# A vision-transformer tower on one core: products of the class key in four groups, one set of statistics in half of the slots, and the last batch routed in six banks

## The chip, the cores and the metric

The kernel runs on one core of a Trainium2 chip. The metric is device time in microseconds for one execution, lower is better. The engines are PE (matrix products into PSUM), DVE (vectors), ACT (exponentials and scaled copies), POOL (small vector work and indirect DMAs) and SP (DMA issue only); each works through its own queue in order and waits on semaphores.

## The reference

Eight images become 1025 tokens of 128 channels each. Two attention blocks with layer norms around them follow, then a mixture of 64 experts, of which each token takes two.

```python
h = concat(cls_tok, tok(x))                     # 8 x 1025 x 128
h = h + attn(_layernorm(h))                     # 8 heads of 16, biases
n = _layernorm(h)                               # input and residual of the block below
# block: 
x1 = layernorm(n, ln1_g, ln1_b)
n = n + softmax(q k / sqrt(16)) v @ wo          # 8 heads of 16
x2 = layernorm(n, ln2_g, ln2_b)
probs = softmax(x2 @ wr); gate_v, gate_i = top_k(probs, 2)
pos = cumsum(one_hot) - one_hot                 # place of the token in its expert, capacity C
y = gelu(buf @ w1 + b1) @ w2 + b2               # per expert, tokens scattered to buf[expert, pos]
out = h + (n + sum_k gate_k * y[expert_k, pos_k])
```

`n` is the layer norm of `h`, and `x1` is a layer norm of `n` once more.

## The kernel before

The attention runs in 16 slots, one for each batch and layer: slot n = 4 * pair + k works on two batches in turn. A slot has 64 steps: 8 heads of 8 chunks of 128 keys. In each step PE issues two products for the row maxima (`maxima`, L482; three heads ahead), two for the scores (`scores`, L499) and the products with the values of the step before (`values`, L509). DVE reduces the maxima (L917), ACT takes the exponentials (L845) into a ring of four buffers `pr`. Maxima and scores go through six banks `ps`, values through one bank `psV`.

Everything else that PE does in a slot goes through one more bank, `psX`, one product after the other: `turn` waits until the reader of the last product has freed it (`xfull` and `xfree`). These are per head the transposes of the row maxima (tm) and of the values (tv), and once a slot the output projection of the layer before (ct0, ct1, oc, o0, o1), the embedding (e0, e1), the transposes of the normalised tokens (nt0, nt1, and ntc for the class token), the projections q0, q1, k0, k1, qc, v0, v1, and the products of the class token (ck, cc, cq, pt, co, cf); in half of the slots also the routing (xa to posb). The class token's key with all queries, ck, is 16 small products (L551, L553).

The table `STEP` says in which step each engine does its part; the engines meet by semaphores only. In slots with k = 1 or 2 (called middle slots here; eight of 16) the first layer of a batch is finished (steps 2 to 9) and the second layer of the same batch prepared: statistics of `hb` on DVE (stat0a to c, L954), scale on POOL (`norm`, L1287 to L1303, with a power, L1300), normalising into `G` on ACT (norm0a to c in steps 13 to 15, L742), statistics of `G` (stat1a to c in 16 to 18), scale on POOL again, normalising into `N` on ACT (norm1a to c in 22, 23, 25), and from step 24 on the transposes of `N` and the projections (L543; ACT writes the high part qh or kh, DVE subtracts it from the bank for the low part, L1007). In slots with k = 3 or 0 a batch's second layer is finished, the next batch embedded and prepared, and one batch routed.

For each head the class token's share of the values is added apart: POOL makes `Ut` (L1338), DVE adds it to U and the class exponential to the denominator `den` (L936), and divides U by it (L946).

After slot 15 the last layer of the last batch is finished and routed through `psX` by the same functions with the slot `Outside(16)`: statistics, x2 (L1183), transposes (L610), logits (L617), maxima and indices (L1050 to L1063), one-hots (L1070), running sums on POOL (`running`, L1345 to L1349) and PE, position products on POOL (`ranks`, L1356), addresses, and the scatter of rows by 18 indirect DMAs (L1367). POOL's scatter of the batch before stands ahead of this on its queue. Then come the experts (L693 on).

## Time and profile before

| | us |
|---|---|
| median of 3 runs | 2698.5 (2691.1 to 2702.34) |
| profiled execution | 2688.88 |
| its span on the core | 2687.1 |
| attention, 114.0 to 2081.3 | 1967.3 |
| between attention and experts, to 2170.8 | 89.5 |
| experts, to 2651.9 | 481.1 |
| end, to 2687.1 | 35.2 |

Busy over the span: PE 86%, DVE 73%, ACT 60%, POOL 30%. Times in the rows are microseconds from the span's start unless they are marked ns; an idle time in brackets is that of the engine just before the instruction, with what ended it. PEclk is the granted clock of PE as a share of full speed.

### The profile page before, as it was taken

How to read it: one execution, taken by the hardware profiler on the slowest of the kernel's cores; microseconds unless marked ns; L12 is line 12 of the kernel's file. 1: busy time of each engine (PE TensorE's matmuls, PEld its weight loads, DVE VectorE, ACT ScalarE, POOL GpSimd, SP SyncE). 2: the span in 40 equal slices, each digit the busy share in tenths (PEclk: the TensorE clock that was granted, in tenths of full speed). 3: DMA queues.
4: the chain of work that ended last, by engine and by line, in shares of the span. 5: the costliest groups of instructions: out<-in, count | busy, mean ns of one | idle time of the engine just before them, and what ended most of it. 6: DMA issues, size and time to landing. Idle time of an engine off the chain costs nothing. (4 is left out here: it accounts for less than half of the span.)

```text
span 2687.1 us, 60087 instructions
## 1 busy us (share of the span) xinstructions
PE 2320.4 (86%) x17992; PEld 1258.4 (47%) x17992; DVE 1968.6 (73%) x4809; ACT 1617.2 (60%) x3289; POOL 812.5 (30%) x1230
## 2 busy tenths in 40 slices
PE   3879999988889999898999998989999269999992
PEld 2334333343434344343333343434333169999992
DVE  2768788888878787888788887878786236656555
ACT  1257777666677777676777666677778024344340
POOL 2032110316130112524110315230112545565562
PEclk9989999999999999999999999999899579999996
DMA  1344212121213112221202121302110234344446
GB/s 38 71 149 127 45 22 46 28 48 46 48 27 54 32 34 47 45 45 28 49 18 48 31 47 34 53 14 42 25 26 3 58 101 123 120 138 125 131 138 217
DMA packets 116566, 169.45 MB, mean 63 GB/s; under 512 B 32231, under 2 KB 68203, under 8 KB 116288
## 3 DMA queue, kind: packets, MB, share of 16 engines
q1 hardware_dynamic: 95488, 130.37, 21.0%
q0 software_dynamic: 20800, 35.68, 4.0%
q8 instruction: 138, 2.26, 0.4%
q14 instruction: 140, 1.15, 0.1%
HBM read 70.61 MB, written 60.99 MB: 49 GB/s over the span
## 5 line engine op out<-in xcount | busy, mean ns | idle before, releaser
L917 DVE TENSOR_REDUCE mxu<-ps 128x1 f32<-128x512 f32 x2048 | 1334.4, 682 | 336.7 <-PE ps L482 325.4
L845 ACT ACTIVATE pr<-ps 128x512 f32<-128x512 f32 x2048 | 1114.2, 594 | 384.7 <-PE ps L499 366.2
L482 PE MATMUL ps<-kst,qst 64*128 64x512 f32 x2048 | 817.6, 475 | 36.4 <-DVE mxu L917 11.8
L499 PE MATMUL ps<-qst,kst 64*128 64x512 f32 x2048 | 818.7, 469 | 17.6 <-ACT pr L845 17.4
L509 PE MATMUL psV<-pr,vt 128*32 128x256 f32 x8192 | 681.2, 405 | 6.2 <-ACT avs L754 3.9
L482 PEld LDWEIGHTS ps<-kst,qst 64*128 64x128 f32 x2048 | 336.1, 193 | 384.1 <-DVE mxu L917 276.0
L499 PEld LDWEIGHTS ps<-qst,kst 64*128 64x128 f32 x2048 | 334.1, 191 | 37.1 <-ACT pr L845 34.8
L509 PEld LDWEIGHTS psV<-pr,vt 128*32 128x32 f32 x8192 | 166.0, 110 | 367.1 <-issue 239.0
L1338 POOL TENSOR_TENSOR Ut<-vcb,pck 128x128 f32<-128x128 f32 x128 | 51.4, 409 | 852.4 <-ACT pck L738 841.9
L1423 POOL DMA_INDIRECT shares<-hb,oidx x256 | 256.8, 1003 | 82.6 <-issue 82.6
L711 PE MATMUL ps<-ctxT,pr 128*128 128x128 f32 x2048 | 240.7, 276 | 0.8 <-DMA ctxT<-in_w 0.4
L711 PEld LDWEIGHTS ps<-ctxT,pr 128*128 128x128 f32 x2048 | 235.5, 192 | 5.4 <-DMA ctxT<-in_w 2.7
L889 ACT ACT_TABLE_LOAD x32 | 41.1, 1283 | 296.1 <-PE ps L703 296.1
L1206 DVE CAST kh<-psX 128x512 fp32r<-128x512 f32 x64 | 44.0, 687 | 200.1 <-PE psX L693 200.0
L889 ACT ACTIVATE pr<-ps,b1t 128x512 f32<-128x512 f32 x256 | 156.8, 693 | 1.0
L1367 POOL DMA_INDIRECT slots_in<-x2w,sidx x144 | 140.8, 978 | 45.7 <-issue 45.7
L701 PE MATMUL ps<-kh,qh 128*128 128x512 f32 x256 | 116.2, 454 | 5.0 <-DVE ql L1212 4.1
L702 PE MATMUL ps<-kh,ql 128*128 128x512 f32 x256 | 102.7, 401 | 0.0
L703 PE MATMUL ps<-kl,qh 128*128 128x512 f32 x256 | 102.4, 400 | 0.0
L1287 POOL TENSOR_TENSOR sm<-st 128x9 f32<-128x9 f32 x32 | 6.8, 212 | 313.5 <-DVE st L954 312.2
L701 PEld LDWEIGHTS ps<-kh,qh 128*128 128x128 f32 x256 | 79.6, 311 | 15.2 <-ACT pr L889 14.6
L1345 POOL TENSOR_TENSOR ohs<-oh 128x576 bf16<-128x576 f32 x8 | 11.3, 1412 | 237.9 <-DVE oh L1070 237.9
(231 smaller groups left out, 2628.1 us busy)
## 6 DMA issues: line engine op xcount, KB each, us to landing
slots_in<-zero POOLq DMA_DIRECT2D x64, 264.0 KB, 4.7
N<-slots_in SPq DMA_DIRECT2D x64, 264.0 KB
qst<-qh SPq DMA_DIRECT2D x256, 64.0 KB
kst<-kh SPq DMA_DIRECT2D x256, 64.0 KB
nT<-in_w SPq DMA_DIRECT2D x64, 256.0 KB, 2.8
ctxT<-in_w SPq DMA_DIRECT2D x64, 256.0 KB
shares<-zero POOLq DMA_DIRECT2D x36, 256.0 KB, 2.6
qst<-ql SPq DMA_DIRECT2D x128, 64.0 KB
```

Of the source, the lines that this page charges most:

```text
L482: pe_.matmul(ps[:, 3 + u % 3, :], qst[half, h // 2, c * P:(c + 1) * P], kst[half, h // 2, 512 * i:512 * i + 512], start=True, stop=True).t ...
L499: pe_.matmul(ps[:, u % 3, :], kst[half, h // 2, c * P:(c + 1) * P], qst[half, h // 2, 512 * i:512 * i + 512], start=True, stop=True).then_ ...
L509: mm = pe_.matmul(psV[32 * j:32 * j + 32, 0:256], vt[:, w, c, h, :], pr[:, t % 4, 256 * j:256 * j + 256], start=(c == 0), stop=(c == NC - 1))
L701: pe_.matmul(ps[:, f, :], w1h[i][:, f:F:FC], xh[i], start=True, stop=False)
L702: pe_.matmul(ps[:, f, :], w1l[i][:, f:F:FC], xh[i], start=False, stop=False)
L703: pe_.matmul(ps[:, f, :], w1h[i][:, f:F:FC], xl[i], start=False, stop=True).then_inc(s["hp"], 1)
L711: mm = pe_.matmul(ps[:, 4 + i, c * P:(c + 1) * P], hid[i][:, f, c * P:(c + 1) * P], w2t[i][:, f, :], start=(f == 0), stop=(f == FC - 1))
L845: act.activation(pr[:, t % 4, 512 * i:512 * i + 512], ps[:, (2 * t + i) % 3, :], ACT.Exp, scale=SCALE).then_inc(s["exp"], 1)
L889: act.activation(hid[i][:, f, :], ps[:, f, :], ACT.Gelu_apprx_tanh, bias=b1t[:, f, bass.ds(e, 1)]).then_inc(s["gl"], 1)
L917: dve.tensor_reduce(mxu[:, w, h, c, i:i + 1], ps[:, 3 + u % 3, :], AX_X, ALU.max).then_inc(s["p1u"], 1)
L1367: pool.indirect_dma_start(out=slots_in, out_offset=bass.IndirectOffsetOnAxis(ap=sidx[:, c, k:k + 1], axis=0), in_=x2w[:, c, :], in_offset= ...
L1423: pool.indirect_dma_start(out=shares, out_offset=bass.IndirectOffsetOnAxis(ap=oidx[:, i, c:c + 1], axis=0), in_=yout[i][:, c, :], in_offse ...
```

## The change

- Middle slots have one set of statistics, of `hb`. POOL's `norm_both` works out the scale of both norms from it (the second by a formula from the variance of the first) and makes `G` itself in two operations over 1152 elements. ACT's normalises of G and DVE's statistics of G are gone; the nine normalises into `N` read `hb`, each counted by itself, one a step.
- A second table, `EARLY`, holds the steps of middle slots from the normalises to the class keys; in the other slots some of these move too.
- `values` runs two steps behind the scores (`LAG`), and ck is issued in four groups over four steps (`CK_PARTS`).
- The class exponential is written as a 17th column of `Ut`, so that one addition, to `Ux`, gives U and denominator.
- The last batch has code of its own. PE's products go to the six banks `ps`, each read in place; statistics and variance are DVE's, POOL has only the power, put between the tenth and the eleventh scatter of the batch before; x2 goes to a second buffer `x2z`, in blocks of five and four; running sums are products with a triangular and a full matrix of ones; position products are DVE's.
- SP loads the first two experts' w1 ahead of its wait for the scatter.

```diff
+LAG = 2
+CK_PARTS = 4
 STEP = {
-    "stat0a": 7, "stat0b": 8, "stat0c": 9, "norm0a": 13, "norm0b": 14, "norm0c": 15,
-    "e0": 14, "e1": 15, "stat1a": 16, "stat1b": 17, "stat1c": 18, "norm1a": 22, "norm1b": 23, "norm1c": 25,
-    "nt0": 24, "nt1": 26, "q0": 28, "q1": 29, "k0": 31, "k1": 32, "ntc": 34, "qc": 36, "ck": 38,
-    "cc": 39, "vc": 47, "v0": 48, "v1": 50,
+    "n1": 22, "n2": 22, "n3": 22, "n4": 23, "n5": 23, "n6": 24, "n7": 24, "n8": 25, "n0": 26,
+    "nt0": 24, "nt1": 26, "q0": 28, "k0": 29, "q1": 31, "k1": 32, "ntc": 33, "qc": 34, "ck": 39,
+    "cc": 41, "vc": 47, "v0": 48, "v1": 50,
+EARLY = {
+    "n1": 13, "n2": 14, "n3": 15, "n4": 16, "n5": 17, "n6": 18, "n7": 20, "n8": 21, "n0": 22,
+    "nt0": 18, "q0": 20, "k0": 22, "nt1": 23, "q1": 26, "k1": 29, "ntc": 30, "qc": 31, "ck": 39, "cc": 40,
+}
+def step(name, k):
+    return EARLY.get(name, STEP[name]) if k in (1, 2) else STEP[name]
...
-                        if c >= 1:
-                            values(n, w, h, c - 1)
+                        if c >= LAG:
+                            values(n, w, h, c - LAG)
...
+                        part = t - step("ck", z.k) + CK_PARTS - 1
+                        if z.nxt and 0 <= part < CK_PARTS:
+                            prepare(z, "ck", (part,))
...
+            pe_.matmul(rest, ones_bf[:, :], before.broadcast_to([P, NC, E]), start=True, stop=False)
+            for c in range(NC):
+                pe_.matmul(rest[:, c:, :], ones_bf[:, :], ohs[:, c:c + 1, :].broadcast_to([P, NC - c, E]),
+                           start=False, stop=False)
+            for c in range(NC):
+                mm = pe_.matmul(rest[:, c, :], lower[:, :], ohs[:, c + 1, :], start=False, stop=(c == NC - 1))
...
+            dve.tensor_tensor(v[0], v[5], v[7], ALU.add).then_inc(s["lvar"], 1)
+            dve.wait_ge(s["lpow"], 1)
...
+            scaled(0, 5)
+            scaled(5, NT)
...
+            def norm_both(z):
...
+                link(pool.tensor_scalar(v[1], v[0], 1.0 + EPS, EPS * EPS, ALU.mult, ALU.add))
+                link(pool.tensor_tensor(v[4], v[1], k[0], ALU.pow))
+                link(pool.tensor_tensor(v[7], v[6], v[4], ALU.mult))
+                pool.tensor_tensor(v[3], v[7], k[4], ALU.mult).then_inc(s["ln"], 2)
+                link(pool.tensor_tensor(v[5], v[2], k[0], ALU.pow))
+                link(pool.tensor_tensor(G[:, w], hb[:, w], v[6].unsqueeze(2).broadcast_to([P, NT, D]), ALU.subtract))
+                pool.tensor_tensor(G[:, w], G[:, w], v[5].unsqueeze(2).broadcast_to([P, NT, D]), ALU.mult
+                                   ).then_inc(s["normg"], 1)
...
-            norm(4 * B - 1)
-            pool.wait_ge(s["x2"], B)
+            pool.wait_ge(s["lvar"], 1)
+            pool.tensor_tensor(sm[:, 4, :], sm[:, 0, :], consts[:, 0, :], ALU.pow).then_inc(s["lpow"], 1)
+            scatter(B - 2, some=range(5, NT), first=False)
+            pool.wait_ge(s["lx"], 2)
             pool.tensor_tensor(G[:, 1], G[:, 1], hb[:, 1], ALU.add).then_inc(s["res"], 1)
-            running(B - 1)
-            ranks(B - 1, Outside(2 * B).turn("posb"))
-            scatter(B - 1)
+            scatter(B - 1, x2z)
```

ACT's queue in a middle slot, before, from the first normalise of G to the first transposed N; an exponential (L845) stands ahead, more of them and the other normalises in the gaps (L754 copies values, L750 row maxima).

```order
L845 ACTIVATE pr<-ps 128x512
L808 ISA
L742 ACTIVATE G<-hb,sm 128x128 x3
...
L754 ACTIVATE avs<-psV 128x256
...
L750 ACTIVATE mT<-psX 8x128
...
L742 ACTIVATE N<-G,sm 128x128 x3
...
L781 ACTIVATE nT<-psX,c,g 128x512
```

The same place of the change: L919 are the exponentials, L839 the normalises into N, L860 copies the transposed N, L869 writes the high part of q.

```order
L919 ACTIVATE pr<-ps 128x512
L838 ISA
L839 ACTIVATE N<-hb,sm 128x128
...
L831 ACTIVATE avs<-psV 128x256
...
L827 ACTIVATE mT<-psX 8x128
...
L860 ACTIVATE nT<-psX,c,g 128x512
...
L869 ACTIVATE qh<-psX 128x512
```

G is no longer ACT's; N takes its place there, and the transposed N and the projections follow within the same steps.

PE's queue in a middle slot, before, at the class-key products, between two steps (L509 values, L482 maxima, L499 scores); the gap behind L553 holds seven more such pairs.

```order
L509 MATMUL psV<-pr,vt 32x256 x4
...
L547 REGISTER_ALU
L551 MATMUL psX<-bdp,qh 128x16
L553 MATMUL psX<-bdp,ql 128x16
...
L482 MATMUL ps<-kst,qst 128x512
L499 MATMUL ps<-qst,kst 128x512
```

The same place of the change (L533 values, L506 maxima, L523 scores, L578 and L580 the class-key products); the first gap behind L580 holds one more such pair.

```order
L533 MATMUL psV<-pr,vt 32x256 x4
...
L574 REGISTER_ALU
L578 MATMUL psX<-bdp,qh 128x16
L580 MATMUL psX<-bdp,ql 128x16
...
L506 MATMUL ps<-kst,qst 128x512
L521 REGISTER_ALU
L523 MATMUL ps<-qst,kst 128x512
```

Where 16 products stood in a row, four now follow each step's values, with maxima and scores between.

POOL's queue behind the last slot, before: the scatter of batch 6, the norm, the sum for the residual (L1414), running sums, position products, and the last scatter.

```order
L1367 DMA slots_in<-x2w,sidx 32768x132 x18
L1287 TENSOR_TENSOR sm<-st 128x9
...
L1300 TENSOR_TENSOR sm<-sm,consts 128x9
...
L1414 TENSOR_TENSOR G<-G,hb 128x1152
L1345 TENSOR_TENSOR ohs<-oh 128x576
L1347 TENSOR_TENSOR run<-run,ones_bf 128x64
L1349 TENSOR_TENSOR run<-run,ohs 128x64 x9
L1356 TENSOR_TENSOR oh<-oh,pos 128x576 x2
L1364 TENSOR_TENSOR tick<-tick 128x1
L1367 DMA slots_in<-x2w,sidx 32768x132 x18
```

The same place of the change: L1610 is the power, L1613 the sum for the residual.

```order
L1558 DMA slots_in<-x2w,sidx 32768x132 x10
L1610 TENSOR_TENSOR sm<-sm,consts 128x9
L1558 DMA slots_in<-x2w,sidx 32768x132 x8
L1613 TENSOR_TENSOR G<-G,hb 128x1152
L1555 TENSOR_TENSOR tick<-tick 128x1
L1558 DMA slots_in<-x2z,sidx 32768x132 x18
```

The power now stands behind ten scatters instead of 18, and the sums and position products are gone from this queue.

## Rows read from the trace of the kernel before

**Rows 1.** Windows of attention and gap: start:end, us, busy us per engine (instructions), PEclk, DMA share, GB/s.

```profile
114.00:2081.30 1967.30, 1785.76 (x14690) 771.04 (x14689) 1601.69 (x3845) 1400.38 (x2960) 479.89 (x821) 0.96 0.21 44
2081.30:2170.80 89.50, 15.45 (x82) 11.49 (x82) 17.78 (x78) 4.90 (x11) 48.16 (x63) 0.53 0.21 54
```

**Rows 2.** Timeline of PE in slot 6: start us, us, line, operation, count [idle before <-releaser].

```profile
917.27 0.49 PE L499 MATMUL ps<-qst,kst 64*128 64x512 f32 x1
...
918.50 0.49 PE L499 MATMUL ps<-qst,kst 64*128 64x512 f32 x1
...
920.79 0.49 PE L499 MATMUL ps<-qst,kst 64*128 64x512 f32 x1
...
922.74 1.13 PE L543 MATMUL psX<-nT,wk 128*128 128x512 f32 x2 [0.66 <-DVE kl L1007]
...
923.80 0.50 PE L499 MATMUL ps<-qst,kst 64*128 64x512 f32 x1
```

**Rows 3.** Groups of instructions in slot 6: busy us, mean ns | idle before, releasers.

```profile
L917 DVE TENSOR_REDUCE mxu<-ps 128x1 f32<-128x512 f32 x129 | 84.2, 682 | 21.3 <-PE ps L482 20.7
...
L954 DVE BATCH_NORM_STATS2 st<-G 128x6 f32<-128x128 f32 x9 | 2.0, 278 | 0.0
...
L535 PE MATMUL psX<-ident,N 128*128 128x128 f32 x8 | 1.3, 288 | 0.5 <-ACT N L742 0.5
...
L936 DVE TENSOR_TENSOR den<-psX,pck 128x8 f32<-128x8 f32 x8 | 1.3, 162 | 0.0
```

**Rows 4.** Windows of steps 13 to 39, slots 5 and 6; columns as in 1.

```profile
763.10:818.60 55.50, 49.78 (x376) 20.87 (x372) 42.05 (x98) 41.33 (x89) 10.20 (x27) 0.92 0.15 32
883.50:937.30 53.80, 48.65 (x376) 20.21 (x372) 42.00 (x98) 41.33 (x89) 9.10 (x22) 0.96 0.14 33
```

**Rows 5.** Timeline of PE at the class-key products of slot 6.

```profile
933.67 0.28 PE L551 MATMUL psX<-bdp,qh 128*128 128x16 f32 x1
...
935.56 0.49 PE L499 MATMUL ps<-qst,kst 64*128 64x512 f32 x1
```

**Rows 6.** Timeline of ACT and PE at the first normalise of slot 5.

```profile
766.49 1.26 ACT L742 ACTIVATE G<-hb,sm 128x128 f32<-128x128 f32 x3 [1.64 <-POOL sm L1303]
...
768.28 0.50 PE L499 MATMUL ps<-qst,kst 64*128 64x512 f32 x1 [1.78 <-ACT pr L845]
```

**Rows 7.** DVE's division of U (ns min/median/max), and one POOL addition in slot 7.

```profile
L946 DVE TENSOR_TENSOR U<-U,den x128: 273/282/2149, 135.8 to 2083.7; 128x128 f32<-128x128 f32 x128
...
1003.77 2.63 POOL L1296 TENSOR_TENSOR G<-G,hb 128x1152 f32<-128x1152 f32 x1
```

**Rows 8.** Waits of the value products' weight loads: us, times, longest.

```profile
PEld psV L509 <- ACT pr L845: 118.7, 322, 0.9
```

**Rows 9.** Timeline between attention and experts, engines POOL, DVE and PE.

```profile
2080.41 1.08 POOL L1367 DMA_INDIRECT slots_in<-x2w,sidx  x1 [0.51 <-issue]
...
2093.31 1.83 DVE L954 BATCH_NORM_STATS2 st<-G 128x6 f32<-128x128 f32 x9
...
2106.46 1.83 POOL L1300 TENSOR_TENSOR sm<-sm,consts 128x9 f32<-128x9 f32 x1
...
2114.21 1.09 PE L610 MATMUL psX<-ident,x2w 128*128 128x128 f32 x4 [21.54 <-DVE x2w L1190]
...
2123.97 0.15 DVE L1050 COPY vtick<-ones_f 128x1 f32<-128x1 f32 x1 [9.91 <-ACT lg L830]
...
2127.55 1.43 DVE L1070 TENSOR_TENSOR oh<-iota,e 128x576 f32<-128x576 f32 x2
...
2129.05 1.40 POOL L1345 TENSOR_TENSOR ohs<-oh 128x576 bf16<-128x576 f32 x1 [12.29 <-DVE oh L1070]
...
2136.79 2.75 POOL L1356 TENSOR_TENSOR oh<-oh,pos 128x576 f32<-128x576 f32 x2 [2.52 <-ACT pos L830]
...
2143.96 1.08 POOL L1367 DMA_INDIRECT slots_in<-x2w,sidx  x1 [0.49 <-issue]
...
2165.77 0.97 POOL L1367 DMA_INDIRECT slots_in<-x2w,sidx  x1 [0.30 <-issue]
```

More of the change, by code:

```diff
@@ L80, in turns @@
         names += (EMBED if k in (3, 0) else ()) + PREPARE
-    order = [(STEP[n], 1, n) for n in names]
+    order = [(step(n, k), 1, n) for n in names]
     order += [(NC * h + 1, 0, "tm%d" % (h + 2)) for h in range(H) if nxt or h + 2 < H]
@@ L674, in _ @@
             z = Outside(2 * B)
-            values(z.n - 1, 1, H - 1, NC - 1)
-            turn_values(z, z.n - 1, H - 1, "tv7")
-            for name in FINISH[1:]:
-                finish(z, name)
-            for name in ROUTE:
-                route(z, name)
+            for c in range(NC - LAG, NC):
+                values(z.n - 1, 1, H - 1, c)
+            last = 2 * B
+            pe_.wait_ge(s["xfree"], z.base)
+            pe_.wait_ge(s["p1u"], UNITS * last + TAKEN_0)
+            pe_.wait_ge(s["avs"], last * H)
@@ new lines, in _ @@
+            for i in range(2):
+                mm = pe_.transpose(ps[:, 0, i * P:(i + 1) * P], avs[:, 1, i * P:(i + 1) * P], ident[:, :])
+            mm.then_inc(s["lp"], 1)
+            pe_.matmul(ps[0:1, 3, 0:D], clc[:, 1:2], wo[:, 1, :], start=True, stop=True).then_inc(s["lp"], 1)
+            pe_.wait_ge(s["ctx"], last * H)
+            for i in range(2):
+                for c in range(4):
+                    mm = pe_.transpose(ps[:, 1 + i, c * P:(c + 1) * P],
+                                       U[:, 1, 4 * i + c, :, :].rearrange("p h c -> p (h c)"), ident[:, :])
+                mm.then_inc(s["lp"], 1)
@@ new lines, in _, with tokens_to_columns @@
+            for i in range(2):
+                pe_.wait_ge(s["lc" if i else "la"], 1)
+                for c in range(4):
+                    mm = pe_.matmul(ps[:, 4 + i, c * P:(c + 1) * P], ctxT[:, 1 + 4 * i + c, :], wo[:, 1, :],
+                                    start=True, stop=True)
+                mm.then_inc(s["lp"], 1)
+            def tokens_to_columns(chunks, bank):
+                for i, c in enumerate(chunks):
+                    mm = pe_.transpose(ps[:, bank, i * P:(i + 1) * P], xz[:, c, :], ident[:, :])
+                mm.then_inc(s["lp"], 1)
@@ new lines, in logits @@
+            def logits(chunks, bank):
+                for i, c in enumerate(chunks):
+                    mm = pe_.matmul(ps[:, bank, i * E:(i + 1) * E], ctxT[:, c, :], wrt[:, :], start=True, stop=True)
+                mm.then_inc(s["lp"], 1)
+            pe_.wait_ge(s["lx"], 1)
+            tokens_to_columns(range(1, 5), 0)
+            tokens_to_columns((0,), 3)
+            pe_.wait_ge(s["la"], 2)
+            logits(range(1, 5), 2)
+            pe_.wait_ge(s["la"], 3)
+            logits((0,), 4)
@@ new lines, in _ @@
+            dve.wait_ge(s["normn"], NT * z.n)
+            dve.wait_ge(s["lacc"], 1)
+            dve.bn_stats(st[:, 0, :], row[:, 0, :])
+            for i in range(2):
+                dve.wait_ge(s["lp"], LP["o%d" % i])
+                cs = slice(1 + 4 * i, 5 + 4 * i)
+                dve.tensor_tensor(row[:, cs, :], columns[i], row[:, cs, :], ALU.add).then_inc(s["lacc"], 1)
+                dve.wait_ge(s["lacc"], 2 + i)
+                for c in range(1 + 4 * i, 5 + 4 * i):
+                    ins = dve.bn_stats(st[:, c, :], row[:, c, :])
@@ L1195, in _ @@
+            link(ins)
+            dve.wait_ge(s["x2f"], B)
+            for k in range(TOPK):
+                dve.tensor_tensor(x2z[:, :, D + 1 + k], rt[:, 3 + k, :], keep[:, k, :], ALU.mult)
+                ins = dve.tensor_tensor(sidx[:, :, k], rt[:, 10 + k, :], rt[:, 6 + k, :], ALU.add)
+            ins.then_inc(s["sidx"], 1)
+            dve.wait_ge(s["sidx"], B)
+            dve.sem_inc(s["gated"], 1)
+            dve.wait_ge(s["res"], B)
             dve.wait_ge(s["gated"], B)
@@ L1402, in pool_slot @@
                 if z.prev and z.k in (3, 0):
-                    scatter(2 * z.pair if z.k == 3 else 2 * z.pair - 1)
+                    if z.nxt:
+                        scatter(2 * z.pair if z.k == 3 else 2 * z.pair - 1)
+                    else:
+                        scatter(B - 2, some=range(5), last=False)
                     if z.k == 0:
```

315 lines of the change are left out of this document (207 added, 108 removed), and 2 rows, old and new, of the table STEP.

## The prediction

> **What bounds the kernel now.** I read the windows by stage first. The attention, 114.0 to 2081.3, takes 1967.3 us with PE busy 1785.76 of it at a mean granted clock of 0.96; the gap between attention and experts takes 89.5 us in which no engine is busy more than about half of the time [rows 1]. The experts and the end stay as they are, so the forecast is about these two stages.
>
> In the attention PE is the bound. A plain step (two maxima, two scores, the value products) begins 1.23 us after the one before it (917.27 to 918.50) [rows 2]. In one middle slot DVE's maxima take 84.2 us of 119.1 and DVE waits 21.3 us, nearly all for PE's maxima [rows 3]. A step that carries half a projection takes 2.29 us (918.50 to 920.79), so that product costs 1.06 by itself; one that also waits for the shared bank takes 3.02 (920.79 to 923.80), a further 0.73, of which the row of 922.74 gives 0.66 as idle, ended by DVE's subtraction out of the bank [rows 2].
>
> The stretch that the change rearranges, steps 13 to 39 of a middle slot, takes 55.5 us in one slot and 53.8 in the next [rows 4]. What PE has to do in it at 1.23 a step: 27 x 1.23 = 33.2; four projections x 1.06 = 4.2; the class-key products 1.9 (933.67 to 935.56) [rows 5]; and the transposes and one-column products, of which the eight of N keep PE busy 1.3 [rows 3]; with three row-maxima transposes, the transposes of values and the columns of the class token, some three and a half times that, I estimate 4.5. Sum 43.8. So 11.7 and 10.0 us are waits and half clock, 10.9 on average. The clock's share: 0.92 and 0.96 in these stretches [rows 4], so 0.08 x 55.5 = 4.4 and 0.04 x 53.8 = 2.2, on average 3.3. The waits are then 7.6 a slot.
>
> One of them is plain: ACT stands 1.64 us at the first normalise of G until POOL has the scale, and PE then waits 1.78 for the exponentials queued behind it [rows 6].
>
> **The change, part by part, middle slots (8 of 16).** The nine statistics of G (2.0 us on DVE [rows 3]) and ACT's nine normalises of G go. The normalises of N take their place in the same steps, one a step instead of three, and the chain of nT, projections and class products starts six steps earlier, so that it no longer meets a transpose of maxima or values in nearly every step from 24 to 36. What stays of the 10.9:
> - the first normalise still waits for POOL's power: the statistics come when they came, and POOL does about ten small operations and one power ahead of `ln`, as before. 1.5 of the 1.78.
> - in the new order three products follow a projection by one step (22 to 23, 26 to 27, 29 to 30), as did 28 to 29, 31 to 32 and 32 to 33: three at 0.73 = 2.2. Nothing is won on these.
> - half clock 0.5 instead of 3.3: this rests on the second stop, before nT, going.
> - other waits 0.7.
> That is 4.9, so 10.9 - 4.9 = 6.0 a slot, **8 x 6.0 = 48**. Bounds: nothing, if the waits move along, to 10.9.
>
> The class-key products in four groups: PE's work is the same 1.9, so PE wins nothing from the split as such; the 1.9 us hole in the scores, which leaves ACT and DVE waiting, is filled. The bank is held for four steps; no other product is due between. I price it at nothing outside the clock term.
>
> POOL gets two new operations over 1152 elements in each middle slot (G less the mean, times the scale). Their like takes 2.63 us [rows 7]. While POOL runs such an operation, DVE's division of U, which reads two operands from SBUF, takes up to 2.149 us instead of 0.282 [rows 7]; the maxima, out of PSUM, are not drawn out. With DVE waiting 21.3 us a slot [rows 3] I price this at nothing; upper bound, if all DVE work stood for both operations, 2 x 2.63 x 8 = 42 us.
> The Trainium skill (SBUF — State Buffer, "Who interferes with whom") states that a DVE instruction with two SBUF inputs and a GpSimd instruction that reads SBUF share a port pair as an exclusive lock, while one with at most one SBUF input, outside the two-port modes, does not contend. That speaks against the new POOL work; the trace agrees on the division (2.149 against 0.282), and since the same rule spares the maxima, the sum by it is also nothing on PE's path.
>
> **The other slots.** Slots 3 and 0 of each round, and the first and last, keep both sets of statistics and the steps of the projections; they get the spread normalises, the split class keys and earlier ntc and qc. I take 2 us for each of 7, between nothing and the 6.0 of a middle slot: **14**.
>
> **LAG and den.** The value products' weights wait 322 times for ACT's exponential, 118.7 us in all or 0.37 a time [rows 8]. The weights are loaded while PE multiplies, so this is mostly not lost; a step later the exponential is long done. The denominator's own operation goes, 128 of 0.162 us [rows 3], 20.7 us on DVE, which has slack. Both together between nothing and 10, taken as **6** (with the first slots' share).
>
> **The last batch.** Before: 18 scatters of batch 6 from 2080.41 on POOL; the last statistics run from 2093.31 for 1.83, to 2095.1; POOL, busy with the scatters, reaches its power at 2106.46 and ends it at 2106.46 + 1.83 = 2108.3 [rows 9]. The spacing of scatters is (2165.77 - 2143.96)/17 = 1.28. Now ten scatters, then the power: 2080.41 + 10 x 1.28 = 2093.2, end 2095.1 if statistics and variance on DVE are there by 2093.2. They should be: six handoffs of the one bank go. Won: 13.2. Step by step behind that: from the power to the first maximum, 2108.3 to 2123.97, 15.7. PE begins its transposes of x2 at 2114.21, so the five turns of the bank take 9.8 of it; now the first block's turns run beside DVE's chain for the second and logits are not copied out. I take half of the 9.8: won 4.9. Maxima, indices and one-hots, 2123.97 to 2129.05, 5.1: the first five of nine blocks are done while the second part's logits are made; I take 3.6, won 1.5. Running sums and positions 2129.05 to 2136.79, 7.7: POOL's sum, 1.40 at 2129.05, and nine dependent additions become one DVE operation and PE products with constant matrices; taken as half, 4.0, won 3.7. Position products, sums, addresses, to the first scatter at 2143.96, 7.2: POOL's products, 2.75, go to DVE, where as many elements of the one-hots took 1.43, and two columns are written ahead: won 1.6 [rows 9]. The 18 last scatters and what waits for them stay. **Sum 13.2 + 4.9 + 1.5 + 3.7 + 1.6 = 25** (24.9). Bounds: 15 if the power is late because DVE's chain is no shorter (2095.1 + 1.5 of variance) and the small operations cost what POOL's did; 30 if they halve. Eight scatters that now come after the power end at about 2105.3, and their landing is needed only for the last columns: hidden behind the logits.
>
> **Sum.** 48 + 14 + 6 + 25 = 93. The profiled execution took 2688.88 us, 9.6 under the median of the three runs, 2698.5: 2688.9 - 93 = 2595.9, and against the median **2605.5, so 2606**.
>
> **Rivals.**
> *Deeper.* All waits in the middle slots go (10 of the 10.9), PE's clock stays up in the other slots too (5 each), LAG and den give 10: 8 x 10 + 7 x 5 + 10 + 25 = 150, about 2550. For it: the clock falls in the stretches that hold the waits (0.92 and 0.96), and 0.04 of 1967 us is 79 us in all [rows 1]. Against: the first normalise still waits. The Trainium skill (TensorE: Matmul & The Clock Gate, "HAM oscillation — how this bites in real kernels") says that a PE which keeps waiting between groups of matmuls is throttled again and starts the next group at the lower clock, so the waits would be paid twice. The rows agree: 0.92 in the stretch with 11.7 us of loss, 0.96 in that with 10.0.
> *Given back in the attention.* The bank's handoffs and ACT's queue only move: 20 us from all slots, 25 from the end: 45, about 2653. For it: the same three handoffs behind a projection, and ACT now has normalises, nT and projection evictions in the same steps.
> *Slower.* ACT's queue decides: in the middle slots each of the ten moved products stands in front of exponentials on ACT, and each stops PE as the normalise did, 1.78 [rows 6]. 17.8 and the old 3.3 of clock are 21.1 in place of 10.9: +82 for eight slots, less 25 at the end: +57, about 2755. It decides from 10.9 + 25/8 = 14.0 us of waits and half clock in the stretch; against it, ACT is busy 41.33 of 53.8 [rows 4], so it can catch up between.
> *No change.* Attention takes back just what the end gives: within 0.5% (13.5 us), about what a measurement can tell from no change.
>
> **Chances.** Forecast 0.57 (2584 to 2634 for itself: 8 us a middle slot and 30 at the end, or 3 and 20); deeper 0.17; given back 0.17; no change 0.05; slower 0.04. Faster by over 0.5%: 0.91, same 0.05, slower 0.04. The range goes to the deeper and the given-back case, 2550 to 2655, outside of which lie the two last and the outer halves of these.
>
> **What would show it.** After: steps 13 to 39 of a middle slot near 48 us instead of 53.8 and 55.5, middle slots near 113 instead of 119.1, mean PEclk of the attention 0.97 to 0.98; the first normalise N still behind POOL's power and PE idle about 1.5 there; no ACT operation on G; division of U drawn out in more slots, with DVE still waiting for PE. At the end, ten scatters, then the power ending some 14.7 us after the first scatter; first scatter of the last batch about 38.5 us after the first of batch 6, instead of 63.55; PE's wait for the expert rows shorter. Wrong if the middle stretch stays at 53 or more, if the clock there does not rise (then 22 of the 48 go), or if DVE's chain keeps the power waiting.

## The result and the profile after

| | before | change |
|---|---|---|
| median, us | 2696.86 (2691.1 to 2702.34, 4 runs) | 2653.14 (2651.02 to 2656.93, 4 runs) |
| span of the profiled execution, us | 2687.1 | 2649.2 |
| ratio | | 0.984 (0.9815 to 0.9865) |

The kernel became 44 us faster; 92.5 were forecast. The time lies inside the range, close to the case in which the attention gives the gain back.

The windows of attention and gap after the change, with the columns of [rows 1]:

```profile
112.70:2068.10 1955.40, 1788.59 (x14678) 788.53 (x14681) 1588.47 (x3646) 1367.76 (x2887) 504.16 (x760) 0.96 0.21 44
2068.10:2133.90 65.80, 15.97 (x99) 11.24 (x96) 24.41 (x94) 3.18 (x8) 37.76 (x36) 0.58 0.30 81
```

The attention takes 1955.4 us instead of 1967.3 and the gap 65.8 instead of 89.5. The whole gain of the span, 37.9, is 1.3 us of an earlier begin, about 11.5 in the attention and 25.0 from the last step of the attention to the end. So the end gave what was forecast, and the attention 12 us where 68 were.

**Middle slots.** Their steps 13 to 39, in the two slots of [rows 4]:

```profile
759.40:808.10 48.70, 45.47 (x374) 19.80 (x370) 41.49 (x84) 37.58 (x80) 11.78 (x14) 1.00 0.22 45
872.70:921.60 48.90, 45.48 (x374) 19.69 (x370) 41.63 (x84) 37.59 (x80) 11.96 (x14) 1.00 0.21 44
```

48.7 and 48.9 us in place of 55.5 and 53.8, and the granted clock is 1.00 in place of 0.92 and 0.96. Over all eight the slots take 916.3 us instead of 962.6: 46.3 won, 48 forecast. Of these an estimated 22 to 27 are clock: the clock record of the trace puts 21.8 us of these slots at 1.2 GHz instead of 75.1. 27 is half of that difference; 22 follows from the last slot below, where 18.2 us at 1.2 GHz lengthened the same work by 7.5. The stop at the first normalise, now of N (as in [rows 6], ACT and then PE):

```profile
762.05 0.49 ACT L839 ACTIVATE N<-hb,sm 128x128 f32<-128x128 f32 x1 [0.89 <-POOL sm L1494]
...
763.08 0.50 PE L523 MATMUL ps<-qst,kst 64*128 64x512 f32 x1 [0.34 <-ACT pr L919]
```

ACT stands 0.89 us for POOL's scale here, and over the eight slots 11.1, or 1.4 a slot; PE's part is smaller, 0.34 in this row and 0.8 a slot on average (1.1 before).

**The other slots.** Here is the surprise: the eight slots with k = 3 or 0 take 1039.1 us instead of 1004.3, 34.8 more, where 14 less were forecast. The steps 31 to 41 of slots 7 and 8, before:

```profile
1038.00:1061.10 23.10, 21.33 (x171) 9.48 (x167) 18.35 (x43) 14.89 (x31) 2.05 (x5) 0.93 0.46 92
1168.70:1191.00 22.30, 20.36 (x171) 9.21 (x167) 18.36 (x43) 14.80 (x32) 2.14 (x5) 1.00 0.47 93
```

and after the change:

```profile
1021.20:1051.30 30.10, 26.51 (x172) 12.12 (x169) 19.07 (x42) 15.59 (x33) 3.48 (x8) 0.77 0.40 80
1159.80:1191.80 32.00, 29.30 (x173) 13.47 (x169) 19.12 (x41) 15.43 (x33) 3.50 (x8) 0.68 0.38 75
```

They take 30.1 and 32.0 us in place of 23.1 and 22.3, at a mean clock of 0.77 and 0.68. PE's own row by row, in slot 7 before (L543 projections, L488 row maxima, L537 the class token of N, L551 the first class-key product, L499 scores):

```profile
1042.27 1.12 PE L543 MATMUL psX<-nT,wk 128*128 128x512 f32 x2 [0.73 <-DVE kl L1007]
...
1045.42 0.27 PE L488 MATMUL psX<-ident,mr 128*8 128x128 f32 x1 [0.79 <-DVE kl L1007]
...
1046.85 0.33 PE L537 MATMUL psX<-ident,N 128*128 128x128 f32 x1
...
1053.27 0.28 PE L551 MATMUL psX<-bdp,qh 128*128 128x16 f32 x1
...
1057.04 0.79 PE L499 MATMUL ps<-qst,kst 64*128 64x512 f32 x1
```

and after the change (L569 projections, L512 row maxima, L563 the class token of N, L578 the first of each class-key group, L523 scores, L596 cc):

```profile
1025.54 1.12 PE L569 MATMUL psX<-nT,wk 128*128 128x512 f32 x2 [0.72 <-DVE ql L1083]
...
1028.68 0.27 PE L512 MATMUL psX<-ident,mr 128*8 128x128 f32 x1 [0.79 <-DVE kl L1083]
...
1029.46 0.33 PE L563 MATMUL psX<-ident,N 128*128 128x128 f32 x1 [0.51 <-ACT mT L827]
...
1033.39 0.49 PE L523 MATMUL ps<-qst,kst 64*128 64x512 f32 x1
...
1035.54 0.27 PE L578 MATMUL psX<-bdp,qh 128*128 128x16 f32 x1 [0.85 <-DVE Ux L1014]
...
1036.08 0.79 PE L523 MATMUL ps<-qst,kst 64*128 64x512 f32 x1
...
1039.19 0.79 PE L523 MATMUL ps<-qst,kst 64*128 64x512 f32 x1
...
1042.30 0.79 PE L523 MATMUL ps<-qst,kst 64*128 64x512 f32 x1
...
1051.10 0.19 PE L596 MATMUL psX<-qkc,bd 128*8 128x1 f32 x2 [0.50 <-ACT mT L827]
```

PE waits for the bank three times between 1025 and 1030: for the low parts of q and k (0.72 and 0.79), and then for ACT's row maxima, because ntc now stands in the same step (0.51). The first two stand in the kernel before as well (0.73 and 0.79); the third is new, and so are the 0.85 of the first class-key group and the 0.50 of cc (1051.10), which shares a step with the row maxima too. From there a score of 512 columns takes 0.79 instead of 0.49: the clock is at 1.2 GHz, and a step takes 3.11 us (1036.08 to 1039.19) as long as the groups run, at a time when PE waits for nothing. Before, the clock fell too (1057.04), behind sixteen class-key products for which PE had not waited, but was back at 1059.68. So a fall does not need a wait just ahead of it.

In the trace as a whole these eight slots have 145.0 us at 1.2 GHz instead of 71.7. Not all of that belongs to the moved products. The seven slots that prepare a next layer take 253.6 us instead of 225.4 in their steps 31 to 45 together, 28.2 more, with 64.9 us at 1.2 GHz instead of 23.9. The last slot prepares nothing and so has none of the moved products, yet its steps 46 to 63 take 7.5 us more, with a clock of 0.72 instead of 1.00 (before, then after the change):

```profile
2055.00:2080.40 25.40, 23.65 (x201) 9.46 (x204) 10.89 (x59) 20.40 (x42) 7.82 (x15) 1.00 0.00 1
2035.10:2068.00 32.90, 31.20 (x201) 11.73 (x202) 10.77 (x57) 20.99 (x42) 10.94 (x19) 0.72 0.00 1
```

PE's longest wait there is the same in both, 1.67 and 1.62 us. Of the 13 changed kernels below, 11 show the slow end of this slot; others_back and back_no_early do not. What decides it is not known: back_no_early and later_sum have the same attention code and take 25.4 and 32.1 us.

**The end.** The rows that answer to [rows 9], from the last statistics to the experts:

```profile
2077.31 0.87 DVE L1279 BATCH_NORM_STATS2 st<-G 128x6 f32<-128x128 f32 x4
...
2079.20 1.82 POOL L1610 TENSOR_TENSOR sm<-sm,consts 128x9 f32<-128x9 f32 x1 [2.57 <-DVE sm L1288]
...
2084.41 1.33 PE L731 MATMUL ps<-ident,x2z 128*128 128x128 f32 x5 [8.46 <-DVE x2z L1301]
...
2088.64 0.76 DVE L1313 MAX8 mv<-ps 128x8 f32<-128x64 f32 x5 [1.75 <-PE ps L736]
...
2093.41 2.60 POOL L1613 TENSOR_TENSOR G<-G,hb 128x1152 f32<-128x1152 f32 x1 [1.33 <-DMA slots_in<-x2w,sidx]
...
2093.74 2.31 DVE L1318 TENSOR_TENSOR rt<-mv 128x9 f32<-128x9 f32 x1
...
2097.70 0.76 DVE L1326 TENSOR_TENSOR ohs<-oh 128x576 bf16<-128x576 f32 x1
...
2101.68 0.69 DVE L1340 TENSOR_TENSOR oh<-ps,oh 128x512 f32<-128x512 f32 x1 [2.27 <-PE ps L763]
...
2107.17 0.99 POOL L1558 DMA_INDIRECT slots_in<-x2z,sidx  x1 [0.50 <-issue]
...
2133.86 1.11 PE L776 MATMUL psX<-ident,N 128*128 128x128 f32 x4 [32.21 <-DMA N<-slots_in]
```

Counted from the end of the attention (2081.0 before, 2068.1 after) the power ends after 13 us instead of 27.3. From there to the first maximum it is 7.6 us instead of 15.7, and from that to the sum of the one-hots 9.1 instead of 5.1: of this 2.1 are one DVE subtraction of nine elements, which takes 2.31 beside POOL's sum at 2093.41, and 1.6 are DVE's wait for the logits of the second four blocks. Running sums and positions take 4.0 instead of 7.7, products to the first scatter 5.5 instead of 7.2.

### The profile page after: what moved, and what is told of

It reads as the page before. It is cut to its first block, busy times and chain, and to the rows that moved or that the text cites. A ratio compares the mean times of both kernels' runs of the same rounds, so it can differ in the third digit from the quotient of the medians.

```text
span 2649.2 us, 59724 instructions
## 1 busy us (share of the span) xinstructions
PE 2322.7 (88%) x17993; PEld 1275.5 (48%) x17993; DVE 1962.7 (74%) x4626; ACT 1581.4 (60%) x3212; POOL 826.6 (31%) x1142
## 4 chain that ended last, share of the span: by engine, by line
PE 43%; issue 28%; DVE 11%; POOL 10%; ACT 3%; DMA 2%; SPq 1%; DVEq 0%; POOLq 0%; ACTq 0%
PE ps L506 11%; PE ps L794 8%; PE psV L533 8%; POOL slots_in L1558 4%; DVE mxu L997 4%; PE ps L784 2%; PE psX L569 2%; PE ps L786 1%; PE ps L785 1%; PE psX L776 1%; PE ps L523 1%; ACT pr L919 1%; PE psX L584 1%; SPq L380 1%; ACT N L839 1%
## 5 line engine op out<-in xcount | busy, mean ns | idle before, releaser
L919 ACT ACTIVATE pr<-ps 128x512 f32<-128x512 f32 x2048 | 1113.3, 594 | 417.3 <-PE ps L523 395.8
L506 PE MATMUL ps<-kst,qst 64*128 64x512 f32 x2048 | 813.4, 473 | 32.6 <-DVE mxu L997 17.2
L523 PE MATMUL ps<-qst,kst 64*128 64x512 f32 x2048 | 814.0, 469 | 9.4 <-ACT pr L919 9.4
L533 PE MATMUL psV<-pr,vt 128*32 128x256 f32 x8192 | 678.7, 404 | 3.7 <-ACT avs L831 3.7
L506 PEld LDWEIGHTS ps<-kst,qst 64*128 64x128 f32 x2048 | 335.3, 193 | 360.0 <-DVE mxu L997 255.1
L523 PEld LDWEIGHTS ps<-qst,kst 64*128 64x128 f32 x2048 | 338.5, 191 | 24.6 <-ACT pr L919 21.6
L533 PEld LDWEIGHTS psV<-pr,vt 128*32 128x32 f32 x8192 | 165.4, 109 | 360.1 <-issue 254.1
L1528 POOL TENSOR_TENSOR Ut<-vcb,Ut 128x128 f32<-128x128 f32 x128 | 53.0, 418 | 878.6 <-ACT Ut L821 863.5
L1558 POOL DMA_INDIRECT slots_in<-x2w,sidx x126 | 124.9, 992 | 39.9 <-issue 39.9
L784 PEld LDWEIGHTS ps<-kh,qh 128*128 128x128 f32 x256 | 79.5, 310 | 16.4 <-ACT pr L969 15.8
L1535 POOL TENSOR_TENSOR ohs<-oh 128x576 bf16<-128x576 f32 x7 | 9.9, 1410 | 242.6 <-DVE oh L1148 242.6
L785 PEld LDWEIGHTS ps<-kh,ql 128*128 128x128 f32 x256 | 80.8, 316 | 0.3
```

Source lines behind the costliest of these rows:

```text
L506: pe_.matmul(ps[:, 3 + u % 3, :], qst[half, h // 2, c * P:(c + 1) * P], kst[half, h // 2, 512 * i:512 * i + 512], start=True, stop=True).t ...
L523: pe_.matmul(ps[:, u % 3, :], kst[half, h // 2, c * P:(c + 1) * P], qst[half, h // 2, 512 * i:512 * i + 512], start=True, stop=True).then_ ...
L533: mm = pe_.matmul(psV[32 * j:32 * j + 32, 0:256], vt[:, w, c, h, :], pr[:, t % 4, 256 * j:256 * j + 256], start=(c == 0), stop=(c == NC - 1))
L784: pe_.matmul(ps[:, f, :], w1h[i][:, f:F:FC], xh[i], start=True, stop=False)
L785: pe_.matmul(ps[:, f, :], w1l[i][:, f:F:FC], xh[i], start=False, stop=False)
L919: act.activation(pr[:, t % 4, 512 * i:512 * i + 512], ps[:, (2 * t + i) % 3, :], ACT.Exp, scale=SCALE).then_inc(s["exp"], 1)
```

## The experiments

Each kernel ran with three timed rounds; ratios are to the kernel before as timed in the same group of runs, with 95% intervals. Its median lay between 2689.2 and 2702.1 us from group to group, so a few us between runs of different groups show nothing. The last two columns are the time at 1.2 GHz, summed over the slots from the trace's clock record of the profiled execution; they hold for that one execution.

| run | median, us | ratio | middle, us at 1.2 GHz | others, us at 1.2 GHz |
|---|---|---|---|---|
| before | 2696.9 | | 75.1 | 71.7 |
| change | 2653.1 | 0.984 (0.9815 to 0.9865) | 21.8 | 145.0 |
| others_back | 2622.9 | 0.9716 (0.9678 to 0.9754) | 28.3 | 96.4 |
| ck_whole | 2645.4 | 0.9801 (0.976 to 0.9843) | 53.3 | 106.4 |
| lag1 | 2656.9 | 0.9844 (0.9801 to 0.9886) | 17.0 | 154.9 |
| no_early | 2671.0 | 0.9882 (0.9832 to 0.9933) | 54.6 | 148.6 |
| turns_others | 2635.8 | 0.9775 (0.975 to 0.98) | 23.1 | 122.8 |
| whole_middle | 2623.9 | 0.9739 (0.9723 to 0.9755) | 47.9 | 83.8 |
| shifted | 2653.5 | 0.9849 (0.9833 to 0.9866) | 25.1 | 109.2 |
| split_two | 2627.4 | 0.9762 (0.9732 to 0.9792) | 27.3 | 93.3 |
| back_lag1 | 2624.1 | 0.9747 (0.9717 to 0.9777) | 20.5 | 77.5 |
| back_no_early | 2620.0 | 0.9742 (0.9709 to 0.9774) | 40.3 | 65.6 |
| later_sum | 2622.7 | 0.9741 (0.9724 to 0.9758) | 43.7 | 95.3 |
| statistics_tail | 2629.4 | 0.9768 (0.9752 to 0.9785) | 47.6 | 92.5 |

**The other slots put back.**

```diff
+LATE = {"ntc": 34, "qc": 36, "ck": 38, "cc": 39}
-    return EARLY.get(name, STEP[name]) if k in (1, 2) else STEP[name]
+    return EARLY.get(name, STEP[name]) if k in (1, 2) else LATE.get(name, STEP[name])
+                        if z.nxt and z.k not in (1, 2):
+                            if t == step("ck", z.k):
+                                prepare(z, "ck")
+                            continue
```

> The change, but in the slots with k = 3 and 0 (and the first) ntc, qc, ck and cc go back to steps 34, 36, 38 (in one piece) and 39. In the trace of the change the eight middle slots gain 46 us together and the eight others lose 35 us, with 72 us more of half clock in these. Theory A: the moved and split products of the other slots bring on their waits (steps 33, 36 to 39 and 41) and the half clock behind them: 2653 - 35, about 2618, the others at 128.4 and 131.8 a slot as before. Theory B: the waits in the other slots are small and the half clock falls on them by chance of phase, wherever any wait stands: only the plain waits at steps 33, 36 to 37 and 41 go, 2 us for 7 slots, about 2639, and half clock of 100 us or more stays in the others.

2622.9 us: 30.3 less than the change. The same steps of slots 7 and 8:

```profile
1019.40:1042.50 23.10, 21.41 (x172) 9.63 (x168) 18.45 (x43) 14.71 (x31) 3.47 (x8) 0.93 0.48 93
1149.60:1171.90 22.30, 20.44 (x173) 9.43 (x169) 18.43 (x42) 14.60 (x31) 3.51 (x8) 1.00 0.43 89
```

23.1 and 22.3 us, as in the kernel before to the tenth, and 1007.7 us for the eight slots. The median's 30 us are near the 35 of theory A and far from the 14 of theory B. In the profiled executions steps 31 to 45 of the seven slots gain 20.7 of them (253.6 to 232.9), and the last slot's end, which has none of the four products, 7.4 (32.9 to 25.5). So the four moved products cost between 21 and 30 us. The time at 1.2 GHz fell from 145.0 to 96.4 and not all the way to 71.7, so A is not the whole of it; slot 0 alone keeps 32.5. PE in slot 7 of this run:

```profile
1026.87 0.27 PE L513 MATMUL psX<-ident,mr 128*8 128x128 f32 x1 [0.79 <-DVE kl L1088]
...
1028.32 0.33 PE L564 MATMUL psX<-ident,N 128*128 128x128 f32 x1
...
1034.66 0.28 PE L579 MATMUL psX<-bdp,qh 128*128 128x16 f32 x1
...
1036.55 0.59 PE L524 MATMUL ps<-qst,kst 64*128 64x512 f32 x1
...
1038.51 0.79 PE L524 MATMUL ps<-qst,kst 64*128 64x512 f32 x1
...
1041.07 0.50 PE L524 MATMUL ps<-qst,kst 64*128 64x512 f32 x1
```

The wait behind k is the same (0.79), but ntc (1028.32) comes a step later and waits for nothing, and the class-key products at 1034.66 find their operand ready. The clock falls here too, at 1036.55 behind the sixteen products, and is back at 1041.07.

**Which of the four.** Two kernels in one piece: everywhere at step 39, and in the other slots alone at step 38, with ntc and qc where the change has them.

```diff
-CK_PARTS = 4
+CK_PARTS = 1
-                    for c in (2 * part + i for part in parts for i in range(2)):
+                    for c in range(NC):
```

> The change, with the class-key products in one piece at step 39 in all slots; everything else as in the change. If the split by itself costs in the other slots (theory A in its narrow form, the half clock at steps 36 to 40 of slots 0, 7 and 8, some 45 us of half clock): about 2630. If the bunched ntc, qc and cc are the cause: about 2653. If the split is worth something in the middle slots (the hole of 1.9 us in the scores): up to 8 x 0.8 = 6 us more than either.

The second, with the other lines of others_back's edit:

```diff
+LATE = {"ntc": 33, "qc": 34, "ck": 38, "cc": 39}
```

> The change, but in the slots with k = 3 and 0 the class-key products stand in one piece at step 38 and cc at 39, as before; ntc and qc stay at 33 and 34, as in the change. Against the run with all four put back (2622.9) it shows what ntc and qc cost, against the change (2653.1) what the split and cc cost in those slots. If the split holds the clock down there: about 2625 to 2630, with half clock of the eight other slots near 96 us as with all four put back (145 in the change). If the two products in step 33 bring it on: about 2645 to 2650.

turns_others: 2635.8, so by the medians split and cc cost the other slots 17.3 us, and ntc and qc another 12.9; its four runs lie between 2627.9 and 2640.2. Neither of the two expected outcomes is met alone; both edits cost. ck_whole: 2645.4, between its two expectations; it wins 14.5 us in the other slots (1024.6 instead of 1039.1) and loses 4.4 in the middle ones. Its other slots take as long as those of turns_others (1024.4), though ck and cc stand at 39 and 41 in one and at 38 and 39 in the other: cc at 41 waits 0.67 us in slot 7 where cc at 39 does not, but no price of it is seen in the sum.

Steps 31 to 45 alone, summed over the seven slots that prepare a next layer, part the kernels more sharply than their medians:

| ntc and qc at | class key in these slots | kernels | steps 31 to 45, us |
|---|---|---|---|
| 34, 36 | one piece, or two groups | before and 7 runs | 225.4 to 232.9 |
| 33, 34 | one piece | turns_others, ck_whole | 243.8, 242.6 |
| 33, 34 | four groups | change, lag1, no_early, shifted | 253.6, 255.2, 254.6, 252.5 |

So the early ntc and qc cost 10 to 18 us there, and the four groups behind them another 9 to 13. The clock record shows how. With ntc and qc early the clock falls in steps 33 to 37 in three to five of the seven slots in every kernel, with one piece ahead of any class-key product; with them at the old places it falls there in none. In slots 3, 7 and 8 of turns_others the 0.51 us of ntc in step 33 is the only new wait of that size ahead of the fall. Once it has fallen it stays down for at most 6.8 us with one piece, and in some slots for 13.7 to 23.9 with four groups.

> The change, but in the slots with k = 3 and 0 ntc and qc stand at 34 and 36 as before, and the class-key products come in two groups of eight at steps 38 and 39, with cc at 41. The runs so far give the split in those slots some 15 us (the eight slots take 1039.1 us in the change, 1024.6 with one piece at 39 and cc at 41) and the places of ntc and qc some 17 (1024.4 against 1007.7). If splitting costs by itself, in the clock: 2630 to 2640. If it costs only where ntc and qc have made PE wait just before: 2623 to 2627.

```diff
+LATE = {"ntc": 34, "qc": 36, "ck": 39, "cc": 41}
+                            if step("ck", z.k) - 1 <= t <= step("ck", z.k):
+                                prepare(z, "ck", range(2 * (t - step("ck", z.k) + 1), 2 * (t - step("ck", z.k) + 2)))
```

2627.4, at the edge of the second outcome: two groups behind the old places of ntc and qc are 4.5 us above others_back, not 15. Its steps 31 to 45 take 231.0 us against 232.9, so even the 4.5 are not seen there. This agrees with a split that is dear only where PE has waited just before, but does not show it: whether four groups behind the old places would cost more than two stays open.

> The other slots as before (ntc 34, qc 36, ck in one piece at 38, cc 39) and the class-key products in one piece in the middle slots too, at step 39. Against 2622.9: if the split is worth nothing on PE, as the prediction priced it, 2623. From the run with one piece everywhere, where the middle slots took 920.7 us instead of 916.3 with 53 us of half clock instead of 22 and 11 us less of the rest, I expect it to give and take: about 2627, with 30 us more of half clock in the middle slots.

This is others_back with CK_PARTS = 1. 2623.9 against 2622.9: in the middle slots the split goes with 20 us less at 1.2 GHz in the profiled execution, and the time is the same. The prediction's price of nothing holds there.

**Is it chance of phase?**

```diff
+            for _ in range(24):
+                pe_.transpose(ps[:, 0, 0:P], ident[:, :], ident[:, :])
             slots(pe_, pe_slot)
```

> The change, with 24 more transposes on PE ahead of the first slot, whose result nothing reads: all slots begin some microseconds later, and nothing else differs. If the half clock of the other slots (145 us) follows from their own waits and the class-key groups: 2653 and the start's delay of 2 to 6 us, the half clock within 20 us of 145. If it is chance of phase between the clock's control and the program: a time that differs by 10 us or more either way, and half clock in other places.

2653.5, as the change, though the first slot begins at 119.2 instead of 112.7. But the time at 1.2 GHz in the other slots is 109.2 and not 145: slot 7, which had 20.5 us, has 3.4, and slot 11 has 20.5 instead of 13.7. So neither outcome is met whole: the time is about that of the first, the places are those of the second, and the time at 1.2 GHz is 36 us lower where 20 were allowed. Which slot is hit does depend on the phase, and the 6.5 us of later begin were won back. The sum of the stretch holds: steps 31 to 45 take 252.5 us against 253.6. The 36 us are for the most part in other steps, 22 of them in steps 0 to 30.

**The early table.**

```diff
-EARLY = { ... }
+EARLY = {}
```

> The change without the early table: middle slots have one set of statistics, but normalise, transpose and project in the steps of the other slots. The prediction laid most of the 6.0 us of a middle slot on the early order. If that holds, the middle slots go back to about 119 or 120 us: 2653 + 8 x 5, about 2693. If half of it comes from the statistics and normalises that are gone: about 2675. If all of it does: 2653.

2671.0, with runs from 2658.9 to 2678.4: the middle slots lose 21.8 us in the profiled one. That looked like half of the gain for the early order, but these slots then have ntc, qc and the split where the change puts them in the other slots. With them at the old places in all slots, and ck in one piece:

> One set of statistics in the middle slots, but no early table, and in all slots ntc 34, qc 36, ck in one piece at 38 and cc 39 as before. What this loses against 2622.9 is the early order's part of the 46 us that the middle slots gain; what it keeps is that of the statistics and normalises that are gone. Without the harm of the earlier ntc and qc, which the run without the early table had in its middle slots too (2671.0): about 2640. If the early order is worth nothing: 2623; if it is worth most: 2660.

2620.0, not 2640, against 2622.9 with the table and 2623.9 with the table and ck in one piece: no worth of the early order is seen. Its four runs lie between 2613.2 and 2624.5, so a few us either way are not excluded. The same stretch of slots 5 and 6 in this run:

```profile
752.30:801.00 48.70, 45.12 (x377) 19.63 (x374) 39.92 (x85) 37.71 (x80) 13.35 (x23) 0.99 0.15 34
865.90:914.70 48.80, 45.03 (x377) 19.52 (x373) 40.00 (x85) 37.76 (x80) 11.93 (x14) 1.00 0.18 37
```

48.7 and 48.8 us, as in the change to a tenth. Over the middle slots steps 13 to 23 take 14.6 us (20.0 before, 20.9 in the change) and steps 24 to 34 take 24.4 (25.1 and 19.5). Without the early table no normalise waits for POOL, since they come at steps 22 to 26; with it ACT waits for POOL's scale at step 15. The two are equal. By elimination what pays is the single set of statistics, with G made by POOL: this run takes 915.5 us in the middle slots, 47 less than before, and 4 less in the others, though LAG and the merged denominator are in all slots. No run puts the second set back.

**LAG.**

```diff
-LAG = 2
+LAG = 1
```

> The change, with the value products one step behind the scores, as before. The prediction gave LAG and the merged denominator 6 us together; the traces show the same 1.23 us for a plain step and the same sums for steps 0 to 12 and 42 to 63, so theory A: no plain effect, 2653 within 5 us apart from shifts of half clock. If LAG hides the wait of the value products for the exponentials: 2659 or more. Theory B (phase): any time from 2635 to 2670, the difference from the change being half of the difference in half clock.

> The other slots as before (2622.9), and the value products one step behind the scores. The prediction gave LAG and denominator 6 together; with LAG 1 in the change 2656.9 was measured against 2653.1, within what the shifting half clock makes. If LAG is worth nothing: 2623 within 4. If it is worth what the prediction gave: 2627 to 2629.

> What is left of the change when the early table, the split, the moved ntc, qc, cc and LAG are all taken back: one set of statistics in the middle slots with normalises one a step, the merged denominator, and the last batch in six banks. If these are what pays: 2620 within 5. If LAG is worth something after all: 2624 or more.

back_lag1 is others_back with LAG = 1, statistics_tail is back_no_early with LAG = 1. Three pairs: 2656.9 against 2653.1, 2624.1 against 2622.9, 2629.4 against 2620.0. LAG 2 is ahead in each, by 3.8, 1.2 and 9.4 us. The first two are what was expected if LAG is worth nothing, the third if it is worth something. Only the third is more than the runs scatter, and there the two profiles differ by 34 us at 1.2 GHz, 17 of them at the end of the last slot. The ten traces with LAG 2 have 255.8 to 258.1 us in steps 46 to 63 of the seven slots, the three with LAG 1 have 260.2 to 261.7; in two of the three pairs steps 31 to 45 take that back. An effect on the whole is not shown; one of up to 6, as forecast, is not excluded.

**POOL's sum at the end.**

```diff
-            pool.wait_ge(s["lx"], 2)
+            pool.wait_ge(s["lohs"], 1)
             pool.tensor_tensor(G[:, 1], G[:, 1], hb[:, 1], ALU.add).then_inc(s["res"], 1)
```

> The run without early table and with ntc, qc, ck and cc as before (2620.0), and at the end POOL's sum for the residual (1152 elements, 2.60 us) waits until DVE has summed the one-hots, instead of for x2. In that run the sum lay beside DVE's subtraction of the two largest logits, 9 elements a partition, which took 2.31 us, as in the change (0.17 before). If the subtraction is held up by POOL's operation: it takes 0.17 again, and the way from the first maximum to the first scatter is 2.1 us shorter; 2618 in the time, which is within its spread. If its length has another cause: it stays at 2.3.

The kernel is back_no_early with this edit. DVE (L1323 the subtraction, L1339 a product of two tiles) and POOL (L1618 the sum) in it:

```profile
2065.79 0.76 DVE L1318 MAX8 mv<-ps 128x8 f32<-128x64 f32 x5 [1.75 <-PE ps L741]
...
2070.89 0.18 DVE L1323 TENSOR_TENSOR rt<-mv 128x9 f32<-128x9 f32 x1
...
2073.56 2.61 POOL L1618 TENSOR_TENSOR G<-G,hb 128x1152 f32<-128x1152 f32 x1 [4.32 <-DVE ohs L1331]
...
2073.98 2.22 DVE L1339 TENSOR_TENSOR rt<-rt 128x9 f32<-128x9 f32 x1
...
2082.18 1.00 POOL L1563 DMA_INDIRECT slots_in<-x2z,sidx  x1 [0.50 <-issue]
```

The subtraction takes 0.18 us and the next operation with two operands in SBUF that meets the sum, L1339, takes 2.22. This one lies where DVE would have waited for PE, so from first maximum to first scatter it is 16.4 us instead of 18.5 (2088.64 to 2107.17 in the change). In back_no_early itself it is 18.5 too. Shown for the operation; the run's median, 2622.7, says nothing on 2 us.

The best kernels of the study, others_back, whole_middle, back_lag1, back_no_early and later_sum, lie between 2620 and 2624 us, at 0.972 to 0.975 of the kernel before, where the change is at 0.984.

## Why the prediction was right or wrong

- **The failed step is the term of the other slots**, "between nothing and the 6.0 of a middle slot: 14". It measured a loss of 34.8. I had bounded it at nothing from below, although the edits there include two products moved one and two steps earlier, next to others, and the split. The rows to see it by were there: a projection's handoff left PE idle for 0.66 us [rows 2], k1 stood at 32, and step 33 already held the row maxima; a second user of the bank in that step had to wait for the first. The prediction laid out the order of the bank for the middle slots alone. Of the 34.8, 28.2 lie in steps 31 to 45 of the seven slots with the moved products, and the runs with these products at their old places take 225.5 to 232.9 us there, near the 225.4 before. The new waits themselves are small, in slot 7 0.51 us in step 33, 0.85 in step 36 and 0.50 in step 41. The larger part is the clock: 41.0 us more at 1.2 GHz in that stretch, an estimated 17 to 21 us of the 28. The other 7.5 came at the end of the last slot, where no moved product stands; their cause stays open.
- **The clock counted on one side only.** The prediction allowed that fewer waits bring the clock up, and priced that (2.8 a slot); that more waits bring it down in the other slots was no rival of mine. In slot 7 PE waited 0.72, 0.79, 0.51 and 0.85 us, the last two new, and then took 3.11 us a step. The Trainium skill (TensorE: Matmul & The Clock Gate, "HAM oscillation — how this bites in real kernels") says that a PE which waits between groups of products is throttled and begins the next group at the lower clock; its case is a PE that waits for DMA. Steps 33 to 37 agree, with the clock falling only in the kernels whose ntc and qc make PE wait there; the falls behind sixteen class-key products (1057.04 before) and at the end of the last slot came without a new wait. The prediction had used the rule for the gain alone, and found it in [rows 4]: 0.92 with 11.7 us of loss, 0.96 with 10.0. But the clock's own share, 4.4 and 2.2, is part of these losses; without it the waits are 7.3 and 7.8, so those two rows did not bear the rule out.
- **Middle slots, 48**: 46.3, of which an estimated 22 to 27 by the clock (22 forecast) and 19 to 24 by waits (26 forecast). The sum was right and its reason half wrong: no worth is seen of the early order, to which the prediction gave the escape from the handoffs; the kernel with one set of statistics and without it gains as much.
- **First normalise**: 1.5 forecast as idle time of PE, 0.8 a slot measured there and 1.4 on ACT. Right in place and too large: the 1.78 it was taken from was one of the long ones (1.1 on average before). Without the early table it goes altogether.
- **The split at nothing**: right in the middle slots (1.0 us between two runs), wrong in the others, 17 us by the medians and 10 in steps 31 to 45 behind the early ntc and qc; for two groups without them nothing is seen. "No other product is due between" was true; the cost came by the clock.
- **POOL's two operations at nothing**: right. They take 2.11 us each; the division of U is drawn out over 0.5 us eight times before and eight times after, never in a middle slot, so that "in more slots" was wrong.
- **LAG and den, 6**: the steps 0 to 12 and 42 to 63 of the middle slots take 24.8 and 36.9 us, 24.8 and 37.2 before. LAG alone gave 1.2 to 9.4 us in three pairs, not clear of the scatter. Whether the 6 was right stays open.
- **The end, 25**: 25.0, of which 23.9 up to the first scatter, with terms that partly cancel: that the sum met is luck in part. The power came 14 us earlier (13.2), though it waited 2.57 for DVE's chain and not for the scatters; logits 8.1 instead of 4.9; maxima and one-hots lost 4.0 instead of winning 1.5, 2.1 of it by the subtraction beside POOL's sum; running sums 3.7 (3.7), products 1.7 (1.6).
- **The rival** "given back in the attention" had the time (2653 against 2653.1) and not the mechanism: the middle slots kept their gain, and it was the other slots that gave it back. That the two numbers agree is luck.

## What to carry to other kernels

An edit of a shared order table is to be costed in every stretch that reads the table, by the same list of who holds the shared bank in which step, and with a lower bound below nothing where anything moves next to something else. Where PE is the bound and its clock falls, new waits of 0.5 to 0.9 us cost more than themselves: here 28 us over seven slots. Where this is paid changes from slot to slot, so sum the same steps over all slots that read the table rather than read one slot, and time each group of entries by itself. A bundle of edits can hide that its best version is a part of it: the kernel without the early table, the split and the moved products was 33 us faster than the whole.

## What the runs showed of the hardware

- A DVE subtraction of two tiles of nine elements a partition took 2.31 us beside a POOL sum over 1152 elements, and 0.18 when the sum was moved, which then drew out another two-operand DVE operation to 2.22. It is what the Trainium skill (SBUF — State Buffer, "Who interferes with whom") says of a DVE instruction with two SBUF inputs beside a GpSimd instruction that reads SBUF. The prediction had looked for this in the attention, where it costs nothing, and not at the end, where DVE is the path.
- The same attention can differ by its clock alone: back_no_early and later_sum have identical code up to the end of the last slot, and their profiled executions have 106 and 139 us at 1.2 GHz and spans of 2611.5 and 2625.1. 6.7 us of that are the end of the last slot, 25.4 and 32.1.
- The clock can fall without a longer wait: at the end of the last slot PE's longest wait is 1.67 us before and 1.62 in the change, and the granted clock there 1.00 and 0.72.
